# Two adaLN sequences on each core: matmuls on ones in the last layer norm, a table load in another place, and rewritten orders for four engines

## The chip, the cores and the metric

The kernel runs on all 8 cores of one Trainium2 chip. Each core takes 2 of the 16 sequences and exchanges nothing with the others. The metric is the device time of the slowest core, in microseconds (us).

## The reference, cut to what matters

Each of 16 sequences is 256 tokens of 128 numbers. A conditioning vector gives shifts, scales and gates (`sa, ca, ga, sb, cb, gb`). Then comes a causal attention of 16 heads, and behind it a block of two layers, each with a local attention of 8 heads and a gated MLP:

```python
h = _layernorm(x) * (1 + ca) + sa
x = x + ga * attn(h)                       # 16 heads, d_k 8, d_v 64, causal
h = _layernorm(x) * (1 + cb) + sb
for l in range(2):                         # inside the ffn block, on h
    q, k, v = split(shift_token(h) @ wqkv[l])
    q, k = rotary_xpos(l2norm(q) * qs[l], l2norm(k) * ks[l])
    h = h + local_attention(q, k, v) @ wo[l]     # windows of 64, 8 heads
    a, g = split(layernorm(shift_token(h)) @ w1[l] + b1[l])
    h = h + (a * gelu(g)) @ w2[l] + b2[l]
x = x + gb * h
```

`shift_token` moves half of the channels by one token.

## The kernel before, in words

**Tiling.** Everything lies transposed, channels on the 128 partitions and the 256 tokens of a sequence along the free axis. A core's two sequences are called S0 and S1. All matmuls are fp32, and the profile shows each of them as two passes (two MATMUL rows); only the matmuls of `warm` (L378) are bf16, on a tile of ones, with one pass each. They write bank `ps_v` and nobody reads what they write.

**Stages of a sequence.** `start` (norm 0, q and k of the causal attention), `values` (v), `enter` (output product `L539` and norm 1), and for both layers `qkv` (six products at L556, 8+8 transposes at L581 and L582 for each of 4 pieces) and `mlp` (output product L539, norm `2 + l`, three steps of two w1 products at L600, three w2 products at L606). Beside them run the heads' own chains: `scores` (L404 causal, L420 local), a masked minimum on VectorE (`maxima`, L791 and L806), exponentials on ScalarE (`exps`, L633 and L641), a reciprocal on VectorE, a multiplication on GpSimd (`norms`), a transpose on TensorE (`turns`, L435), a copy of it to SBUF (`keeps`, mostly VectorE L826), the product with v (`contexts`, L455 causal, L475 local) and its copy (`ctx_keeps`; VectorE L844 in the local attention). VectorE also does the sums of squares (L896) and the rotary products (L927, L272).

**A norm** goes TensorE `ln`: centring product (L484), ScalarE Square (L666), TensorE mean of squares (L489), ScalarE Ln (L669) and Exp (L671), VectorE multiplication (L850) and scale and shift (L858), and then the product that reads it.

**Tables of ScalarE.** Ln and Exp of one set (`natural_log_exp_and_others`) serve the whole program but for Gelu (L730), whose set is loaded ahead of the first Gelu of a piece. The last step of `mlp` on ScalarE is a written load of the exp-and-log set (L732), a step of its own in the order. Where no such load stands between a Gelu and a Ln, the compiler puts one ahead of the Ln and another ahead of the Exp.

**What sets the order.** Each engine's program is written as Python generators, one for each chain and one for each sequence. A string per engine in `ORDER` says, letter by letter, which generator takes its next step (`follow`, L101): `a` and `b` are S0 and S1, `s t v` scores, turns and contexts, `e k c` exponentials and copies on ScalarE, `m k r c x y` minima, copies, reciprocals, context copies and the rotary products of S0 and S1 on VectorE, `l n a b` tables, normalizations and keys on GpSimd. Within a generator the order never changes, and every engine works through its own list strictly in that order; semaphores do the rest. SyncE's queue has an order of its own, which is not in the table.

**Lines that the steps below touch.** `WARM` L50, `warm` L378, `ln` L481, `mlp` L587 and L723, `norm` steps L669 and L671. In the last layer of S1 (`spread`, L290) the w1 products have banks of their own, so that all six are issued at once; in every other piece the third w1 step waits for the first two Gelus (L598).

Of the kernel before, what the change touches and what calls it, by code (L numbers as in the profile page):

```python
# [33 lines left out]
DEPTH = 2  # L34
# [12 lines left out]
UW = INNER  # L47
ROWS = QG * DK

WARM = [16, 4, 14]  # L50

NSB = 2
QUAD = 4
# [25 lines left out]
def evac_by_vector(i):  # L79
# [3 lines left out]

ORDER = {
    "pe": (
        "aaaasaaasaatstbtbttvbtbstbtbtvtstbtbtstvtaaataatvtstaaatatvtstattvtatatabtbaatvatbatbavsbbbbababtsbb"
        "btbvtbbatbabvsbbaasatatvtabtabvabbaaabbaaabababbbbaabbabsbabbabstbtsbbvtsattvtaaatvatabvbabbabbaaabb"
        "bbabb"),
    "act": (
        "aaaaaaeeeaeeekabebeekecbbbbeeekebeeecebkeeeeckceeeakeeceaeekeeaaakacaacaaaaceababebbebbebbbbbbbbeeae"  # L90
        "aeaabbaaaaabbaaaabbabbbbeaabbebebebbeeeeaaabbbab"),
    "dve": (
        "aaammmmarammmmrrakkmkbmmrmkbrmkmkmrmbkrmkmmkmbrmrkmkmkrmrkmkrakmmmrkmkrmkmmakrrkakaaaakaxxxakxakxxxm"
        "xbrmbmmrbbkbrkbcbrkbyybyybkyyyycmmarmrkmrkarckkcaaababaaaaaxbbbxabaxxabbbxxxbbmxyybyrbmybmrmkyyyykrm"
        "mrckrmkrmkrckrakckacbaaabbabbbab"),
    "pool": (
        "nnnlnnnnlnnnlnnlnnnnaaaannnbbnbbnnnnaaaabbnbbnnnnnnn"),
}


# [51 lines left out]
def build(nc, xT_in, wmod_in, qk_in, wv_in, wo_a_in, wqkv_in, qks_in, wo_l_in, w1_in, w2_in, cols_in,  # L152
          masks_in, lnmats_in, tables_in, out):
    with ExitStack() as ctx:
# [147 lines left out]
        def at(s, n):  # L302

            return (D0[s if n else 0], D1[s if n else 0])
# [67 lines left out]
        def _(pe):  # L372
            mm = nc.tensor.matmul

            def need(name, s, k):
                pe.wait_ge(S[name][s], k)

            def warm(n):  # L378


                for _ in range(n):
                    mm(ps_v[:, 0:T], ones[:, 0:P], ones[:], start=True, stop=True)  # L382

            def modulation(dst, js):

                for j in js:
                    last = mm(dst[:, j * NS:(j + 1) * NS], wmod[:, j * D:(j + 1) * D], silu[:, 2, :], start=True, stop=True)
                last.then_inc(setup_pe, 1)

            pe.wait_ge(setup, 1)  # L390
            warm(WARM[0])

# [88 lines left out]
            def ln(s, n, src):  # L481

                xc, var = at(s, n)
                mm(xc[:, 0:T], centre, src, start=True, stop=True).then_inc(S["ln_xc"][s], 1)  # L484
                yield
                if (s, n) == (0, 0):
                    warm(WARM[1])
                need("ln_sq", s, n + 1)
                mm(var[:, 0:T], mean, sq[s][:], start=True, stop=True).then_inc(S["ln_var"][s], 1)  # L489
                if (s, n) == (0, 0):  # L490
                    pe.wait_ge(L["wmod_first"], 16)
                    pe.wait_ge(setup, 5)
                    modulation(mod_first, (0, 1))
                    warm(WARM[2])
                yield

            def start(s):
                if s:
                    need("v_sb", 0, 2 * NT)
                pe.wait_ge(L["lnmats"], 16)  # L500
                pe.wait_ge(L[f"xT{s}"], 16)
                yield from ln(s, 0, xT[:, s, :])
                need("ln_h", s, 1)
                pe.wait_ge(L["w_qk"], 16)
                for a, bank in enumerate((D1[0], D0[0])):
                    mm(bank[:, 0:T], w_qk[:, a * P:(a + 1) * P], hT[s][:], start=True, stop=True
                       ).then_inc(S["qk_ps"][s], 1)
                    yield
                if s == 0:
                    pe.wait_ge(L["wmod_rest"], 16)  # L510
                    modulation(mod_rest, range(2, 6))
                    yield
# [33 lines left out]
            def enter(s):  # L546
                yield from project(s, 0)
                need("res", s, 1)
                yield from ln(s, 1, x1T[s][:])
# [37 lines left out]
            def mlp(s, l):  # L587
                need("l_qkT", s, NU * (l + 1))
                yield from project(s, 1 + l)
                need("sh", s, 4 + 4 * l)  # L590
                yield from ln(s, 2 + l, hs[s][:])
                need("ln_h", s, 3 + l)
                pe.wait_ge(L["w_1"], 16)

                steps, result = mlp_places(s, l)
                for k, blocks in enumerate(steps):
                    if k == 2 and not spread(s, l):
                        need("gg", s, NHC * l + 2)  # L598
                    for g, c, place in blocks:
                        last = mm(place, w_1[:, l, g, c * P:(c + 1) * P], hT[s][:], start=True, stop=True)  # L600
                    last.then_inc(S["w1_ps"][s], 1)
                    yield
                pe.wait_ge(L["w_2"], 16)
                for c in range(NHC):
                    need("u", s, NHC * l + c + 1)
                    last = mm(result, w_2[:, l, c, :], u[s][:, c, :], start=(c == 0), stop=(c == NHC - 1))  # L606
                    if c == NHC - 1:
                        last.then_inc(S["w2_ps"][s], 1)
                    yield
# [421 lines left out]
```

## Time and profile before

| what | us |
|---|---|
| three runs: 180.03, 180.15, 180.41, median | 180.15 |
| the profiled execution, whole | 180.14 |
| its span, first to last instruction, slowest core (core 1) | 178.3 |
| around the span | 1.8 |
| spans of the eight cores | 175.9 to 178.3 |
| of these cores 0, 1 and 6, at a mean granted clock of 0.990 | 178.2, 178.3, 178.3 |
| S1's first qkv product of layer 0; of layer 1; its last centring product | 79.0; 126.85; 163.5 |
| TensorE busy on core 1 | 154.9 |
| VectorE busy | 130.3 |
| ScalarE busy | 127.6 |
| GpSimd busy | 55.9 |

The page describes one core, here core 1. A busy share is a mean over the whole span. A row of the timeline gives start and length in us, engine, line, operation, tiles, count, and in brackets how long the engine had been idle and on whose result it waited. Granted clock 1.00 is 2.4 GHz on TensorE, 0.50 is 1.2 GHz.

### The profile page before, as it was taken

The page shows a single profiled execution, that of the slowest core. Times are in us where ns is not written, and L with a number is a line of the kernel's source. Part 1 is how long each engine was busy: PE and PEld are TensorE (multiplying, and loading weights), DVE is VectorE, ACT ScalarE, POOL GpSimd, SP SyncE. Part 2 cuts the span into 40 slices and gives each one's busy share as a digit, 9 for nine tenths or more (in the row PEclk, how much of TensorE's full clock was granted, in tenths as well). Part 3 has the DMA queues.
Part 4 walks back from the last instruction along what each step waited for, and adds up shares of the span by engine and source line. Part 5 has one row for each costly group of instructions (what it writes and reads, how often), then busy time and mean ns, then how long its engine had stood idle before and what let it go on. Part 6 is the DMA issues. An engine that isn't in the chain of part 4 may idle for free.

```text
span 178.3 us, 3844 instructions; the slowest of 8 cores (175.9 to 178.3 us)
## 1 busy us (share of the span) xinstructions
PE 154.9 (87%) x1278; PEld 105.7 (59%) x1278; DVE 130.3 (73%) x494; ACT 127.6 (72%) x403; POOL 55.9 (31%) x82
## 2 busy tenths in 40 slices
PE   7988889999998999976979679897997597998593
PEld 5753565567664558852667468553664486875382
DVE  1349688775779599768899885566999999875343
ACT  3259799993799874669934967389778979526923
POOL 0003845765853622113520440002132525600000
PEclk9999999999999999999999999999999999999969
DMA  5999800000000002000020000000200200000001
GB/s 136 242 312 322 291 16 0 0 4 0 0 6 0 0 2 64 0 4 2 0 59 4 0 0 4 0 0 2 61 0 4 59 4 0 4 0 2 0 0 59
DMA packets 3251, 7.39 MB, mean 41 GB/s; under 512 B 544, under 2 KB 1696, under 8 KB 3104
## 3 DMA queue, kind: packets, MB, share of 16 engines
q1 hardware_dynamic: 2800, 6.63, 12.4%
q10 hardware_dynamic: 432, 0.53, 1.3%
q8 instruction: 10, 0.16, 0.4%
q14 instruction: 9, 0.07, 0.1%
HBM read 5.84 MB, written 0.26 MB: 34 GB/s over the span
## 4 chain that ended last, share of the span: by engine, by line
PE 59%; DVE 22%; ACT 11%; issue 5%; POOL 1%; DVEq 0%
PE ps_t L435 10%; PE ps_d L539 7%; PE ps_v L455 7%; DVE prob_local L806 6%; PE ps_d L556 5%; PE ps_d L600 5%; PE ps_v L475 4%; DVE probT L826 4%; PE ps_s L404 3%; PE ps_v L382 2%; DVE rot L927 2%; PE ps_d L581 2%; PE ps_d L522 2%; PE ps_d L582 2%; DVE ss L896 2%
## 5 line engine op out<-in xcount | busy, mean ns | idle before, releaser
L347 POOL TENSOR_TENSOR prob_causal<-prob_causal,inv_causal 128x256 f32<-128x256 f32 (+1 forms) x32 | 25.6, 826 | 30.7 <-DVE inv_causal L833 30.7
L826 DVE COPY probT<-ps_t 128x384 f32<-128x384 f32 (+1 forms) x40 | 24.3, 607 | 10.0 <-PE ps_t L435 9.9
L633 ACT ACTIVATE prob_causal<-prob_causal,nmx_causal 128x128 f32<-128x128 f32 x64 | 28.3, 447 | 1.2 <-DVE nmx_causal L791 1.2
L353 POOL TENSOR_TENSOR prob_local<-prob_local,inv_local 128x512 f32<-128x512 f32 x16 | 16.6, 1039 | 32.4 <-DVE inv_local L837 32.4
L641 ACT ACTIVATE prob_local<-prob_local,nmx_local 128x128 f32<-128x128 f32 x64 | 24.9, 393 | 2.3 <-DVE nmx_local L806 2.0
L556 PE MATMUL ps_d<-w_qkv,hs 128*128 128x512 f32 x48 | 24.2, 606 | 1.6 <-DVE hs L857 0.9
L363 POOL TENSOR_TENSOR raw<-raw,rn 128x256 f32<-128x256 f32 x16 | 9.5, 612 | 36.2 <-DVE rn L914 36.2
L435 PE MATMUL ps_t<-tables,prob_causal 128*128 128x128 f32 x96 | 16.7, 282 | 2.8 <-DVE probT L826 2.8
L435 PEld LDWEIGHTS ps_t<-tables,prob_causal 128*128 128x128 f32 x96 | 10.5, 140 | 14.2 <-issue 11.6
L806 DVE CUSTOM_DVE_ANT_0 prob_local<-ps_s,masks,rn 128x128 f32<-128x128 f32 x64 | 18.3, 346 | 0.9 <-PE ps_s L420 0.7
L581 PE MATMUL ps_d<-tables,rot 128*128 128x128 f32 x64 | 15.0, 276 | 1.0 <-DVE rot L272 0.9
L582 PE MATMUL ps_d<-tables,rot 128*128 128x128 f32 x64 | 14.8, 272 | 0.0
L719 ACT ACTIVATE qkT<-ps_d 128x512 f32<-128x512 f32 x16 | 9.4, 595 | 7.3 <-PE ps_d L582 7.3
L435 PE MATMUL ps_t<-tables,prob_local 128*128 128x128 f32 x64 | 10.1, 280 | 4.8 <-DVE probT L826 4.3
L600 PE MATMUL ps_d<-hT,w 128*128 128x256 f32 x42 | 11.8, 402 | 2.8 <-DVE hT L858 1.7
L927 DVE TENSOR_TENSOR rot<-raw,table 128x512 f32<-128x512 f32 x16 | 12.1, 758 | 0.7 <-POOL raw L363 0.7
L633 ACT ACTIVATION_READ_ACCUMULATOR prob_causal<-prob_causal,nmx_causal 128x1 f32 x64 | 12.3, 193 | 0.0
L641 ACT ACTIVATION_READ_ACCUMULATOR prob_local<-prob_local,nmx_local 128x1 f32 x64 | 12.2, 191 | 0.0
L556 PEld LDWEIGHTS ps_d<-w_qkv,hs 128*128 128x128 f32 x48 | 8.0, 189 | 7.1 <-issue 3.3
L455 PE MATMUL ps_v<-probT,rot 128*64 128x256 f32 (+1 forms) x128 | 12.2, 332 | 0.0
L697 ACT ACTIVATE squares<-ps_d 128x512 f32<-128x512 f32 x16 | 9.6, 600 | 3.5 <-PE ps_d L556 3.2
L791 DVE CUSTOM_DVE_ANT_0 prob_causal<-ps_s,masks 128x128 f32<-128x128 f32 (+1 forms) x32 | 9.9, 353 | 2.8 <-PE ps_d L404 2.8
(112 smaller groups left out, 338.4 us busy)
## 6 DMA issues: line engine op xcount, KB each, us to landing
w_qkv<-in_wqkv SPq DMA_DIRECT2D x1, 1536.0 KB, 13.6
vl<-vl SPq DMA_DIRECT2D x8, 128.0 KB, 2.3
w<-in_w SPq DMA_DIRECT2D x1, 768.0 KB, 15.4
w_v<-in_wv SPq DMA_DIRECT2D x1, 512.0 KB, 7.4
w_oa<-in_wo_a SPq DMA_DIRECT2D x1, 512.0 KB, 9.4
w_ol<-in_wo_l SPq DMA_DIRECT2D x1, 512.0 KB, 15.0
w<-in_w SPq DMA_DIRECT2D x1, 384.0 KB, 15.8
tables<-in_tables SPq DMA_DIRECT2D x1, 320.0 KB, 7.9
```

Source lines behind the costliest of these rows:

```text
L347: last = nc.gpsimd.tensor_tensor(p, p, inv[0][:, two, t:t + 1].broadcast_to(p.shape), ALU.mult)
L353: nc.gpsimd.tensor_tensor(p, p, inv[1][:, i % NR[1], :].rearrange("p (w b) -> p w b", b=1).broadcast_to(p.shape), ALU.mult).then_inc(norme ...
L435: last = nc.tensor.transpose(ps_t[:, b * P:(b + 1) * P], prob[m][:, i % NR[m], b * P:(b + 1) * P], ident)
L455: last = mm(ps_v[j * DV:(j + 1) * DV, cols], V[s][:, t, v:v + DV], probT[0][:, (c * QUAD + h) % NPT[0], of], start=t == 0, stop=t == 1)
L556: return mm(bank[s], hs[s][:, t * P:(t + 1) * P], w_qkv[:, l, c * UW:(c + 1) * UW], start=True, stop=True)
L581: mm(DB[n % 2][s][:, cols], rot1[s][:, n, cols], ident, start=j == 0, stop=False, is_transpose=True)
L582: last = mm(DB[n % 2][s][:, cols], rot2[s][:, n, cols], ident, start=False, stop=j == HL // 2 - 1, is_transpose=True)
L600: last = mm(place, w_1[:, l, g, c * P:(c + 1) * P], hT[s][:], start=True, stop=True)
L633: A(p[:, cols], p[:, cols], ACT.Exp, scale=-1.0, bias=nmx[0][:, slot, t:t + 1], accum_out=sums[0][:, slot, t:t + 1]).then_inc(exped, 1)
L641: A(p[:, cols], p[:, cols], ACT.Exp, scale=-1.0, bias=nmx[1][:, slot, b:b + 1], accum_out=sums[1][:, slot, b:b + 1]).then_inc(exped, 1)
L806: last = V_.tensor_tensor_reduce(out=prob[1][:, slot, b * P:(b + 1) * P], in0=ps_s[:, j, p * T + t * P:p * T + (t + 1) * P], in1=mask_loca ...
L826: V_.tensor_copy(probT[m][:, i % NPT[m], :], ps_t[:, 0:n]).then_inc(kept, 1)
```

## The change

1. `WARM` gets two more numbers, 3 and 12. In TensorE's `ln`, for S1 and its norm 3 (the last norm of the program), 3 matmuls on ones stand between the centring product and the mean of squares, and 12 behind the mean of squares.
2. The four strings of `ORDER` are new. The number of steps of each generator is the same.

```diff
-WARM = [16, 4, 14]
+WARM = [16, 4, 14, 3, 12]
...
 ORDER = {
     "pe": (
-        "aaaasaaasaatstbtbttvbtbstbtbtvtstbtbtstvtaaataatvtstaaatatvtstattvtatatabtbaatvatbatbavsbbbbababtsbb"
+        "aaaasasaatstatatbtbtstvtbbtvtstbtbtvtbbtsataaatvaaatasatattstaatatvtaatvatabtabtbbtsvtatavsbbbbtbtbv"
...
@@ ln, on TensorE
                 yield
                 if (s, n) == (0, 0):
                     warm(WARM[1])
+                elif s and n > DEPTH:
+                    warm(WARM[3])
                 need("ln_sq", s, n + 1)
                 mm(var[:, 0:T], mean, sq[s][:], start=True, stop=True).then_inc(S["ln_var"][s], 1)
                 if (s, n) == (0, 0):
...
                     warm(WARM[2])
+                elif s and n > DEPTH:
+                    warm(WARM[4])
                 yield
```

Lines behind L50 carry a number that is 2 or 4 higher in the changed file (L600 is L604 there, L730 is L734).

**ScalarE, the end of the program.** Names are tiles, with the sequence as their last digit; `rot10` and `rot11` are where Gelu writes. Before:

```order
L666 ACTIVATE sq0<-ps_d 128x256
L669 ACTIVATE rstd0<-ps_d,bias 128x256
L671 ACTIVATE rstd0<-rstd0 128x256
L730 ACT_TABLE_LOAD
L730 ACTIVATE rot10<-ps_d,cols 128x256 x3
L666 ACTIVATE sq1<-ps_d 128x256
L669 ACT_TABLE_LOAD
L669 ACTIVATE rstd1<-ps_d,bias 128x256
L671 ACT_TABLE_LOAD
L671 ACTIVATE rstd1<-rstd1 128x256
L730 ACT_TABLE_LOAD
L730 ACTIVATE rot11<-ps_d,cols 128x256 x3
```

Now:

```order
L670 ACTIVATE sq0<-ps_d 128x256
L673 ACTIVATE rstd0<-ps_d,bias 128x256
L675 ACTIVATE rstd0<-rstd0 128x256
L734 ACT_TABLE_LOAD
L734 ACTIVATE rot10<-ps_d,cols 128x256 x3
L736 ACT_TABLE_LOAD
L670 ACTIVATE sq1<-ps_d 128x256
L673 ACTIVATE rstd1<-ps_d,bias 128x256
L675 ACTIVATE rstd1<-rstd1 128x256
L734 ACT_TABLE_LOAD
L734 ACTIVATE rot11<-ps_d,cols 128x256 x3
L736 ACT_TABLE_LOAD
```

The written load of S0's `mlp` has moved from the very end to the place between S0's Gelu and S1's Square. The two loads ahead of S1's Ln and Exp are no longer there.

**TensorE, the end of the program.** `hs1`, `sq1`, `hT1` belong to S1's norm, `hT0` and `rot20` to S0's MLP. Before:

```order
L539 MATMUL ps_d<-ctxT1,w_ol 128x256
L600 MATMUL ps_d<-hT0,w_1 128x256 x2
L539 MATMUL ps_d<-ctxT1,w_ol 128x256 x2
L600 MATMUL ps_d<-hT0,w_1 128x256 x2
L484 MATMUL ps_d<-hs1,lnmats 128x256
L489 MATMUL ps_d<-sq1,lnmats 128x256
L600 MATMUL ps_d<-hT0,w_1 128x256 x2
L606 MATMUL ps_d<-rot20,w_2 128x256 x2
L600 MATMUL ps_d<-hT1,w_1 128x256 x2
```

Now:

```order
L604 MATMUL ps_d<-hT0,w_1 128x256 x2
L543 MATMUL ps_d<-ctxT1,w_ol 128x256 x2
L604 MATMUL ps_d<-hT0,w_1 128x256 x2
L484 MATMUL ps_d<-hs1,lnmats 128x256
L382 MATMUL ps_v<-ones 128x256 x3
L491 MATMUL ps_d<-sq1,lnmats 128x256
L382 MATMUL ps_v<-ones 128x256 x12
L610 MATMUL ps_d<-rot20,w_2 128x256 x2
L604 MATMUL ps_d<-hT1,w_1 128x256 x2
```

S0's last w1 products (`hT0`) now stand ahead of S1's norm, S1's last output products (`ctxT1`) behind S0's second w1 step, and the 3 and 12 matmuls on ones stand in the norm.

**VectorE, where S1's second layer begins** (`ss1<-squares1` is its first sum of squares; `rn0` marks the minima of S0's second layer, `rot10`, `rot20` its rotary products). Before:

```order
L272 TENSOR_TENSOR rot20<-raw0,table 128x512
L909 TENSOR_TENSOR rsq0<-rn0 128x16
L911 SCALAR_TENSOR_TENSOR rsq0<-ss0,rsq0 128x16
L914 SCALAR_TENSOR_TENSOR rn0<-rsq0,rn0 128x16
L896 TENSOR_REDUCE ss1<-squares1 128x8 x2
L902 TENSOR_SCALAR ss1<-ss1 128x16
L927 TENSOR_TENSOR rot10<-raw0,table 128x512
L272 TENSOR_TENSOR rot20<-raw0,table 128x512
L927 TENSOR_TENSOR rot10<-raw0,table 128x512
L909 TENSOR_TENSOR rsq1<-rn1 128x16
L911 SCALAR_TENSOR_TENSOR rsq1<-ss1,rsq1 128x16
L914 SCALAR_TENSOR_TENSOR rn1<-rsq1,rn1 128x16
```

Now:

```order
L841 RECIPROCAL inv_local<-sums_local 128x4
L810 ISA prob_local,nmx_local<-ps_s,masks,rn0 128x128
L810 ISA nmx_local 128x1
L810 ISA prob_local,nmx_local<-ps_s,masks,rn0 128x128
L810 ISA nmx_local 128x1
L810 ISA prob_local,nmx_local<-ps_s,masks,rn0 128x128
L810 ISA nmx_local 128x1
L810 ISA prob_local,nmx_local<-ps_s,masks,rn0 128x128
L810 ISA nmx_local 128x1
L841 RECIPROCAL inv_local<-sums_local 128x4
L900 TENSOR_REDUCE ss1<-squares1 128x8 x2
L906 TENSOR_SCALAR ss1<-ss1 128x16
```

Before, S0's rotary products of the second half (`rot10`, `rot20`) and all its minima stand behind the first sums of S1. Now three minima steps of S0 (of four minima each) and all its rotary products stand ahead of them. On TensorE the same shift puts three transposing pieces and both score steps of S0's second layer ahead of S1's first product `L556` of the second layer. Where S1's first layer begins, two turns (L435) and one context step (L475) of S0, with three copies L826, two reciprocals and one copy L844 on VectorE, now stand ahead of it. Everything else that stood ahead of these two places still does.

## Rows read from the trace of the kernel before

**Rows 1.** The page: busy time of the engines, its share, instructions.
```profile
PE 154.9 (87%) x1278; PEld 105.7 (59%) x1278; DVE 130.3 (73%) x494; ACT 127.6 (72%) x403; POOL 55.9 (31%) x82
```
**Rows 2.** Span and mean granted clock of two cores.
```profile
core 1: 178.3 us, clock 0.990
core 2: 176.9 us, clock 1.000
```
**Rows 3.** Core 1, busy time by engine in stretches; the clock behind them.
```profile
79.00:126.85 47.85, 40.70 (x313) 27.32 (x313) 37.51 (x122) 33.69 (x96) 10.82 (x13) 1.00 0.03 7
126.85:163.50 36.65, 32.08 (x355) 23.75 (x353) 32.46 (x123) 26.25 (x93) 11.87 (x14) 1.00 0.07 16
...
170.00:172.00 2.00, 2.00 (x7) 1.59 (x6) 0.39 (x1) 0.84 (x2) 0.00 (x0) 0.55 0.00 0
```
**Rows 4.** Timeline, TensorE: S1's first products of layer 0.
```profile
79.01 1.98 PE L556 MATMUL ps_d<-w_qkv,hs 128*128 128x512 f32 x4 [0.94 <-DVE hs L857]
```
**Rows 5.** Chain that ended last: start, time that a piece adds, work.
```profile
67.07 0.11 PE ps_d L581
...
71.03 1.03 PE ps_s L420 x32
...
99.36 0.19 DVE inv_local L837
...
117.88 0.86 PE ps_d L600 x4
...
131.64 0.60 DVE rot L927
...
147.04 0.27 DVE prob_local L806
...
155.06 0.44 PE ps_t L435 x4
155.49 1.05 PE ps_v L475 x24
```
**Rows 6.** Timeline, core 1, from S1's last norm to the end.
```profile
163.24 1.21 ACT L730 ACTIVATE rot<-ps_d,cols 128x256 f32<-128x256 f32 x3 [0.40 <-PE ps_d L600]
...
164.32 0.39 ACT L666 ACTIVATE sq<-ps_d 128x256 f32<-128x256 f32 x1
...
164.74 1.28 ACT L669 ACT_TABLE_LOAD   x1
...
164.77 0.70 PE L489 MATMUL ps_d<-sq,lnmats 128*128 128x256 f32 x2 [0.58 <-ACT sq L666]
...
165.31 1.03 PE L600 MATMUL ps_d<-hT,w 128*128 128x256 f32 x4
...
166.52 1.28 ACT L671 ACT_TABLE_LOAD   x1
...
167.82 0.42 ACT L671 ACTIVATE rstd<-rstd 128x256 f32<-128x256 f32 x1
...
169.27 1.18 PE L600 MATMUL ps_d<-hT,w 128*128 128x256 f32 x4 [1.66 <-DVE hT L858]
...
175.71 0.48 DVE L964 SCALAR_TENSOR_TENSOR xn<-ps_t,mods,rstd 128x256 f32<-128x256 f32 x1 [0.40 <-PE ps_t L606]
```
**Rows 7.** Timeline, core 1, TensorE: S0's last norm, without loads.
```profile
157.65 0.70 PE L489 MATMUL ps_d<-sq,lnmats 128*128 128x256 f32 x2
...
160.34 1.13 PE L600 MATMUL ps_d<-hT,w 128*128 128x256 f32 x4
```
**Rows 8.** Timeline, core 2: S1's last w1 products and the end.
```profile
169.51 1.13 PE L600 MATMUL ps_d<-hT,w 128*128 128x256 f32 x4 [1.66 <-DVE hT L858]
...
174.26 0.48 DVE L964 SCALAR_TENSOR_TENSOR xn<-ps_t,mods,rstd 128x256 f32<-128x256 f32 x1 [0.40 <-PE ps_t L606]
```
**Rows 9.** Matmuls on ones: 14 of norm 0 (timeline); all (line L382, ns shortest/median/longest).
```profile
7.16 1.69 PE L382 MATMUL ps_v<-ones 128*128 128x256 bf16 x14
...
L382 PE MATMUL ps_v<-ones x34: 269/421/421, 1.2 to 8.6; 128*128 128x256 bf16 x34
```

More of the change, by code:

```diff
@@ L85 @@
     "pe": (
-        "aaaasaaasaatstbtbttvbtbstbtbtvtstbtbtstvtaaataatvtstaaatatvtstattvtatatabtbaatvatbatbavsbbbbababtsbb"
-        "btbvtbbatbabvsbbaasatatvtabtabvabbaaabbaaabababbbbaabbabsbabbabstbtsbbvtsattvtaaatvatabvbabbabbaaabb"
+        "aaaasasaatstatatbtbtstvtbbtvtstbtbtvtbbtsataaatvaaatasatattstaatatvtaatvatabtabtbbtsvtatavsbbbbtbtbv"
+        "tbbatbvbaaabababbaasbbasataataatvatavbbbbababaabbsababbbsbbbbtbbbbtsbvtbtsvaataatavatbbtavabbabbaabb"
         "bbabb"),
     "act": (
-        "aaaaaaeeeaeeekabebeekecbbbbeeekebeeecebkeeeeckceeeakeeceaeekeeaaakacaacaaaaceababebbebbebbbbbbbbeeae"
-        "aeaabbaaaaabbaaaabbabbbbeaabbebebebbeeeeaaabbbab"),
+        "aaaaaaeeeeeekaeeeaebkbeeecbbbkebceebkeecebeeekceeaeaekeeaaaaeckaeaeacaeaakecaaecebbebbbbbbabbabbaabb"
+        "eeeeaaaaaababaaabbaaeebbbbbbbbebbebebeeeaaaabbbb"),
     "dve": (
-        "aaammmmarammmmrrakkmkbmmrmkbrmkmkmrmbkrmkmmkmbrmrkmkmkrmrkmkrakmmmrkmkrmkmmakrrkakaaaakaxxxakxakxxxm"
-        "xbrmbmmrbbkbrkbcbrkbyybyybkyyyycmmarmrkmrkarckkcaaababaaaaaxbbbxabaxxabbbxxxbbmxyybyrbmybmrmkyyyykrm"
-        "mrckrmkrmkrckrakckacbaaabbabbbab"),
+        "aaammmmarmmmmrarkmmkrakmmrkmkbkmbrmmkrkkmmrbmkmbkrmkmmrmrakmmkrmkmarkmrakamakmamaxxxrkakaxakxxrkmxkx"
+        "rkmmrbkmrkbrckbkbbcbbaybybyybayyyymamaarmmrkarrkakacakacabxxaxaxbaxxxbxmbbmbrmrbbbmbbbybyyybkyrykmyr"
+        "ykrmckmrcmkakrrckakcabaaabbbbbab"),
     "pool": (
-        "nnnlnnnnlnnnlnnlnnnnaaaannnbbnbbnnnnaaaabbnbbnnnnnnn"),
+        "nnnnlnlnnnnlnnlnnnaananannnnbbbbnnnnaaaannbbbnbnnnnn"),
 }
```

## The prediction

> **What bounds the kernel now.** I read the page first [rows 1]. TensorE is busy for 154.9 of a span of 178.3 us, VectorE for 130.3 and ScalarE for 127.6: no engine is full, so the time is made of stretches with different limits. The next view is that of the cores [rows 2]. Core 1, and two more like it, takes 178.3 us at a mean granted clock of 0.990; core 2, the slowest of the others, takes 176.9 at 1.000. Same program, 1.4 us apart.
>
> In stretches [rows 3], cut at S1's first products of layer 0 and layer 1 and at its last centring product, 126.85 to 163.5 is VectorE's: 32.46 of 36.65 us. In 79 to 126.85 TensorE has 40.70 of 47.85 us and VectorE 37.51, so there is room in both. At 170 to 172 us TensorE's granted clock is 0.55, that is, the 1.2 GHz level for nearly all of it. The timeline shows why the end is slow [rows 6]: S1's Square begins at 164.32, then ScalarE loads a table for Ln (1.28 us) and another for Exp (1.28), the result reaches the w1 products only at 169.27, TensorE has then been idle for 1.66 us, and the clock is low right behind that.
>
> The sum is made against the profiled execution, 180.14 us whole with a span of 178.3; the median of the three runs is 180.15, the same.
>
> **Part 1, the table load.** S0's last norm shows what a norm takes where the tables fit: from its mean-of-squares product at 157.65 to its w1 products at 160.34, 2.69 us [rows 7]. S1's takes 169.27 - 164.77 = 4.50 us [rows 6]. The two loads cost 1.81 us there. The change puts one load of 1.28 ahead of the Square in their place. It can begin when S0's Gelus end, at 163.24 + 1.21 = 164.45, and ends at 165.73; the Square then starts at 165.75 instead of 164.32, the mean of squares, 0.45 behind it as before, at 166.20, and S1's w1 products 2.71 later (part 2), at 168.91. That is 0.36 earlier. In addition S0's second w1 step no longer stands behind S1's two output products; the Gelus waited 0.40 for it after their table was in [rows 6], and with that they begin 0.40 earlier: 0.76 in all. S0's third w1 step (0.86 for 4 passes [rows 5]) has moved ahead of S1's centring product, but it follows two Gelus, ends under the load, and costs nothing; without the load as cover it would cost its 0.86. The bounds are 0.3 (Gelus no earlier) and 1.8 (S1's Square comes so late that the load lies under a wait). I take **-0.5**.
>
> A load's own price is read from row to row: the second load runs from 166.52 to 167.80 and Exp starts at 167.82 [rows 6]. The Trainium skill, ScalarE: Activation LUTs, section "What ACT_TABLE_LOAD costs", gives 1283 ns for the load and about 1380 ns of drain with it for every switch. By that the one load saved would be worth 1.38 us more; the rows agree with the first figure and show 0.02 us in place of the second, so it stays a small rival.
>
> **Part 2, the matmuls on ones.** 14 of them take 1.69 us and the shortest single one 0.269 [rows 9], so they follow each other by (1.69 - 0.27) / 13 = 0.11 us. Three are 0.33 us and stand in a wait of 0.58 for the Square [rows 6]: free. Twelve are 1.31 us. From the mean of squares to S1's w1 products TensorE then needs 0.54 (164.77 to 165.31 [rows 6]) + 1.31 + 0.86 for S0's two w2 products of 4 passes (priced like 4 passes of L600 [rows 5]) = 2.71 us, and the norm needs 2.69 [rows 7]. They tie; the cost is 0.02. If the norm were quicker, or the passes slower, the surplus would come on top one for one. What it buys: TensorE has no hole ahead of S1's last w1 products. The price of the low clock is read from two cores. From these products to the last VectorE instruction core 1 takes 175.71 - 169.27 = 6.44 us and core 2 takes 174.26 - 169.51 = 4.75 [rows 6, 8], 1.69 less. But the slowest core counts, and core 2 without any fall had 176.9 [rows 2]: 178.3 - 176.9 = 1.4. The bounds are 0 (the clock falls all the same) and 1.7. I take **-1.4**.
>
> **Part 3, the orders.** The rewritten lists let S0 run further ahead of S1. Two places measure it, S1's first product of its first and second layer, at 79.01 [rows 4] and at 126.85, where the stretches are cut [rows 3].
> - Ahead of the first now stand two turns (0.44 each) and one context step (1.05) of S0 [rows 5]: 1.93 us of TensorE. TensorE had a hole of 0.94 there [rows 4]. So it comes 1.0 later.
> - Ahead of the second now stand three transposing pieces (8 passes of 0.11 = 0.88 each) and two score steps (1.03 each) [rows 5], 4.70 us; 1.93 of the other place no longer count here, so the stretch between the two gets 2.8 us more. Taken one for one: 2.8 later. The bound below is 0, since TensorE has 7 us of holes there and VectorE 10 [rows 3].
> - VectorE loses from the stretch behind it 4 rotary products (0.60), 12 minima (0.27) and two reciprocals (0.19), 6.0 us in all, and gets S0's two residual steps, which stood behind S1's last residual, at under 0.48 each, the last row of [rows 6]: 5.1 less, where it is busy for 89% [rows 3, 5]. One for one: 5.1 earlier. The bound on the other side is 0, if S1's own chain of steps sets this stretch.
>
> The sum is 1.0 + 2.8 - 5.1 = **-1.3**, with ends at -4.1 and +3.8. I take the value between because all three terms have a full engine or a measured hole behind them, and neither end has. GpSimd (56 of 178 us busy [rows 1]) changes place in its lists as well and has room for it; the SyncE queue's own order is the same, and each shifted copy of v is still asked for many steps ahead of its reader. The reshuffling inside the causal stage I price at nothing: everything that stood ahead of S1's first layer still does.
>
> **Sum:** 180.14 - 0.5 - 1.4 - 1.3 = 176.94, so **176.9 us**.
>
> **The rivals.**
> - *The middle swallows the added work.* The holes between the two places take the 2.8 us. Then the orders give 1.0 - 5.1 = -4.1, and 180.14 - 4.1 - 1.9 = 174.1 us. For it: the holes of rows 3. Against it: holes are waits of a chain, not free time. 0.13.
> - *The clock falls anyway*, at this gap or at another that the new lists open, on at least one of eight cores. Then part 2 gives nothing: 178.3 us. For it: core 2 kept its clock behind the same hole of 1.66 us [rows 8], so a fall depends on more than the hole. Against: with 12 matmuls the hole is gone. 0.10.
> - *S1's chain sets the last stretch* (the slower side). S1's second layer begins 1.0 + 2.8 = 3.8 us later, at about 130.6; from there it must run its products, rotary products, scores and eight score blocks in sequence, and if the 36.65 us of that stretch are this chain's waits, taking S0's work out of VectorE gives nothing back. 180.14 + 3.8 - 1.9 = 182.0 us. It decides from where the stretch shrinks by less than 1.9 us. Against: VectorE at 32.46 of 36.65. 0.11.
> - *A load costs its drain too* (the rule of ScalarE: Activation LUTs in the Trainium skill). What it would do is take 1.38 us more off S1's norm: 175.6 us. The rows show no such time. 0.02.
> - That the written load does not reach the Ln is excluded by the built list: no load stands between S1's Square and its w1 wait.
>
> **How the numbers follow.** The forecast has 0.64, and its own range is 175.6 to 178.2. The range for 8 in 10 goes down to the first rival, 174.1, and up to 179.2, which is the clock's fall with the load at its small end and half of the orders' term (180.14 - 0.3 - 0.65). It leaves out the slow rival and its neighbours. A measurement of this kernel can tell about 0.2% from no change, 0.36 us. All but the slow rival give faster, 0.89; 0.03 of that I put within 0.2%, for cases between 179.2 and 180.5. So faster 0.86, same 0.03, slower 0.11.
>
> **What would show it.** Right: no core with a granted clock under 1 between S1's last norm and its last w2 product; TensorE without a hole ahead of S1's last w1 products; one load between S0's Gelus and S1's Square, and 2.7 us from mean of squares to w1 products; S1's first product of layer 0 at about 80.0, of layer 1 at about 130.6, and its last norm's centring product at about 162, against 163.5. Wrong: the first product of layer 1 at 130.6 or later with the last centring product more than 34.7 us behind it (36.65 less 1.9), a core at the 1.2 GHz level near 168 us, or ScalarE's Square of S1 waiting for something other than the load.

## The result and the profile after

| | before | after |
|---|---|---|
| median | 180.14 us (180.03 to 180.41) | 178.32 us (177.88 to 178.41) |
| ratio to before, 95% interval | | 0.990 (0.9875 to 0.9922) |
| profiled execution, whole; span of its slowest core | 180.14; 178.3 | 178.41; 176.6 |
| spans of the cores | 175.9 to 178.3 | 173.5 to 176.6 |

The change is 1% faster. The forecast was 176.9, so 1.4 us of it did not come. Some executions of the kernels below were in a slower state (e1 once 196.3 us, with one die's cores at a granted clock of 0.82 to 0.84), and the medians leave these out. The first view to read is that of the cores (span, mean granted clock), after:

```profile
core 0: 173.5 us, clock 0.999
core 1: 174.4 us, clock 0.990
core 2: 174.7 us, clock 0.990
core 3: 175.8 us, clock 0.981
core 4: 176.4 us, clock 0.981
core 5: 174.5 us, clock 0.990
core 6: 175.8 us, clock 0.981
core 7: 176.6 us, clock 0.981
```

Before, three cores stood at 0.990 and the others at 0.998 to 1.000. Now seven stand at 0.990 or 0.981, and core 0 alone shows what the change does at full clock; its clock reads below 1.00 only in the last half microsecond, behind its last w2 product. The page of core 7 (busy time and instructions; granted clock in 40 slices of the span) says where the others lose theirs:

```profile
PE 159.8 (90%) x1293; PEld 107.2 (61%) x1293; DVE 130.2 (74%) x494; ACT 126.2 (71%) x402; POOL 56.6 (32%) x82
...
PEclk9995699999999999999999999999999999999999
```

VectorE is as busy as it was, ScalarE has one load less (402 instructions, 126.2 us), TensorE 15 matmuls more and 4.9 us more of busy time [rows 1]. Most of these are neither the 15 matmuls (1.6 us) nor other work, but the same matmuls at a lower clock: slices 4 and 5 are at 0.5 and 0.6, and no slice at the end is, where before 170 to 172 us stood at 0.55 [rows 3]. TensorE's timeline of core 7 there:

```profile
12.16 1.05 PE L387 MATMUL ps_v<-silu,wmod 128*128 128x2 f32 x8
14.87 0.58 PE L404 MATMUL ps_s<-raw 32*128 32x128 f32 x2 [1.65 <-DVE nmx_causal L795]
...
16.46 3.78 PE L526 MATMUL ps_d<-w_v,hT 128*128 128x512 f32 x4
```

and the stretches of core 7 (busy time of the five engines, granted clock, DMA share, GB/s):

```profile
12.00:14.00 2.00, 1.22 (x15) 0.97 (x8) 1.59 (x11) 0.91 (x5) 0.00 (x0) 0.96 1.03 328
14.00:16.00 2.00, 1.13 (x16) 0.97 (x16) 1.79 (x13) 2.00 (x10) 0.00 (x0) 0.50 0.97 319
16.00:18.00 2.00, 2.00 (x10) 0.84 (x3) 1.43 (x12) 1.44 (x7) 1.61 (x2) 0.50 0.92 288
18.00:20.00 2.00, 2.00 (x3) 0.57 (x2) 0.99 (x7) 1.13 (x6) 0.93 (x2) 0.50 0.91 292
```

The new TensorE list puts S0's second score step (L404) ahead of its first v products (L526). The score step waits for VectorE's minima, TensorE idles for 1.65 us with products behind it that could have run, and its clock is at the 1.2 GHz level from 14 to 20 us: four v passes take 3.78 us. Core 0 has the same hole and keeps its clock; the same four take 1.98. The clock does not follow the hole at a fixed distance. On core 3 (first row below, half a microsecond with TensorE's busy time, its granted clock, and DMA) it falls at about 12.8 us, 0.3 behind the start of the hole; on core 1 (second row) at about 14.8, 1.1 behind its end:

```profile
12.50:13.00 0.50, 0.03 (x1) 0.80 1.02 328
```
```profile
14.50:15.00 0.50, 0.50 (x5) 0.84 1.05 270
```

So the hole's length alone does not say when the clock falls. The rows of core 0 at full clock, the v products first and then the places that the prediction named:

```profile
15.04 1.98 PE L526 MATMUL ps_d<-w_v,hT 128*128 128x512 f32 x4
...
81.52 0.70 PE L560 MATMUL ps_d<-w_qkv,hs 128*128 128x512 f32 x1
...
129.38 1.12 PE L560 MATMUL ps_d<-w_qkv,hs 128*128 128x512 f32 x2
...
162.25 0.70 PE L484 MATMUL ps_d<-hs,lnmats 128*128 128x256 f32 x2
...
163.43 0.70 PE L491 MATMUL ps_d<-sq,lnmats 128*128 128x256 f32 x2
163.96 1.47 PE L382 MATMUL ps_v<-ones 128*128 128x256 bf16 x12
...
166.14 1.11 PE L604 MATMUL ps_d<-hT,w 128*128 128x256 f32 x4
...
170.86 0.48 DVE L968 SCALAR_TENSOR_TENSOR xn<-ps_t,mods,rstd 128x256 f32<-128x256 f32 x1 [0.40 <-PE ps_t L610]
```

On core 7 the product of 81.52 starts at 84.62, 3.10 later than on core 0, and its span ends 3.1 later (176.6 against 173.5). Core 7 had begun its first q and k product 0.69 later (9.55 against 8.86), so 2.4 of the 3.1 come between there and 84.62. From the first q and k product to S1's last centring product core 0 takes 153.39 us and the seven others 154.6 to 155.9: the fall costs a core 1.2 to 2.5 us. Nothing behind gives any of it back. Next, ScalarE on core 0 around S1's last norm:

```profile
160.26 1.21 ACT L734 ACTIVATE rot<-ps_d,cols 128x256 f32<-128x256 f32 x3 [0.79 <-PE ps_d L604]
161.49 1.28 ACT L736 ACT_TABLE_LOAD   x1
162.99 0.38 ACT L670 ACTIVATE sq<-ps_d 128x256 f32<-128x256 f32 x1 [0.22 <-PE ps_d L484]
```

The load is over at 162.77 and the Square still waits 0.22 us for its centring product: the load costs nothing. From centring to S1's w1 products it is 166.14 - 162.25 = 3.89 us, where core 1 of before took 169.27 - 163.49 = 5.78 [rows 6; 163.5 for the centring product in the table of before].

### The profile page after: what moved, and what is told of

The parts are those of the page before. It is cut to its first block, busy times and chain, and to the rows that moved or that the text cites. A ratio compares the mean times of both kernels' runs of the same rounds, so it can differ in the third digit from the quotient of the medians.

```text
span 176.6 us, 3873 instructions; the slowest of 8 cores (173.5 to 176.6 us)
## 1 busy us (share of the span) xinstructions
PE 159.8 (90%) x1293; PEld 107.2 (61%) x1293; DVE 130.2 (74%) x494; ACT 126.2 (71%) x402; POOL 56.6 (32%) x82
## 4 chain that ended last, share of the span: by engine, by line
PE 65%; DVE 19%; ACT 8%; issue 3%; DMA 2%; POOL 1%; DVEq 0%; ACTq 0%
PE ps_d L560 10%; PE ps_t L435 10%; PE ps_v L455 7%; PE ps_d L543 6%; PE ps_s L404 4%; PE ps_d L526 4%; PE ps_d L604 4%; PE ps_v L475 4%; DVE prob_local L810 4%; PE ps_s L420 3%; PE ps_d L484 3%; DMA lnmats<-in_lnmats 2%; DVE rot L272 2%; PE ps_d L585 2%; DVE rot L931 2%
## 5 line engine op out<-in xcount | busy, mean ns | idle before, releaser
L353 POOL TENSOR_TENSOR prob_local<-prob_local,inv_local 128x512 f32<-128x512 f32 x16 | 17.3, 1084 | 35.3 <-DVE inv_local L841 35.2
L435 PEld LDWEIGHTS ps_t<-tables,prob_causal 128*128 128x128 f32 x96 | 11.2, 143 | 12.5 <-issue 11.1
L435 PE MATMUL ps_t<-tables,prob_causal 128*128 128x128 f32 x96 | 16.8, 285 | 1.1 <-DVE probT L830 1.0
L586 PE MATMUL ps_d<-tables,rot 128*128 128x128 f32 x64 | 14.8, 273 | 0.0
L585 PEld LDWEIGHTS ps_d<-tables,rot 128*128 128x128 f32 x64 | 9.0, 140 | 6.1 <-issue 6.0
L900 DVE TENSOR_REDUCE ss<-squares 128x8 f32<-128x512 f32 x16 | 10.9, 680 | 1.8 <-ACT squares L701 1.7
L435 PE MATMUL ps_t<-tables,prob_local 128*128 128x128 f32 x64 | 9.9, 278 | 2.3 <-POOL prob_local L353 1.9
## 6 DMA issues: line engine op xcount, KB each, us to landing
w_qkv<-in_wqkv SPq DMA_DIRECT2D x1, 1536.0 KB, 12.8
```

What stands on the lines that cost most here:

```text
L353: nc.gpsimd.tensor_tensor(p, p, inv[1][:, i % NR[1], :].rearrange("p (w b) -> p w b", b=1).broadcast_to(p.shape), ALU.mult).then_inc(norme ...
L435: last = nc.tensor.transpose(ps_t[:, b * P:(b + 1) * P], prob[m][:, i % NR[m], b * P:(b + 1) * P], ident)
L585: mm(DB[n % 2][s][:, cols], rot1[s][:, n, cols], ident, start=j == 0, stop=False, is_transpose=True)
L586: last = mm(DB[n % 2][s][:, cols], rot2[s][:, n, cols], ident, start=False, stop=j == HL // 2 - 1, is_transpose=True)
```

## The experiments

Twelve kernels ran, each beside the kernel before on the same chip. Matmuls on ones write what nobody reads, and no variant leaves out a part of the computation.

| label | kernel | median us | ratio (95%) |
|---|---|---|---|
| e3_before_warm | before + ones | 178.79 | 0.9927 (0.9913 to 0.9942) |
| e4_before_table | before + load ahead of Square | 179.63 | 0.9974 (0.9964 to 0.9985) |
| e5_before_both | before + ones + load | 181.21 | 1.0056 (1.0041 to 1.0070) |
| e13_before_tail | e5 + two letters moved | 178.39 | 0.9901 (0.9887 to 0.9915) |
| e14_orders_alone | after - ones, old place of the load | 181.52 | 1.0069 (1.0045 to 1.0094) |
| e6_after_oldload | after, old place of the load | 180.03 | 0.9989 (0.9980 to 0.9999) |
| e1_head | after + v products first | 177.47 | 0.9846 (0.9826 to 0.9865) |
| e2_head_nowarm | e1 - ones | 176.80 | 0.9821 (0.9805 to 0.9838) |
| e7_after_fill | after + 15 ones in the early hole | 176.95 | 0.9822 (0.9806 to 0.9839) |
| e9_fill_nowarm | e7 - ones of the last norm | 176.94 | 0.9821 (0.9805 to 0.9837) |
| **e11_fill_mid** | e7 + 15 ones in a second hole | **175.43** | 0.9742 (0.9729 to 0.9756) |
| e12_fill_mid_nowarm | e11 - ones of the last norm | 176.17 | 0.9783 (0.9769 to 0.9797) |

### Is it the early hole?

The theory is that the early fall costs what is missing, and that it goes with the hole; the rival, that slow matmuls in the head cost nothing by the end; with e7 comes a second one, that mending this hole moves the fall to the next. **e1_head** moves the score step behind two v steps, one letter of TensorE's list:

```diff
-        "aaaasasaatstatatbtbtstvtbbtvtstbtbtvtbbtsataaatvaaatasatattstaatatvtaatvatabtabtbbtsvtatavsbbbbtbtbv"
+        "aaaasaaaststatatbtbtstvtbbtvtstbtbtvtbbtsataaatvaaatasatattstaatatvtaatvatabtabtbbtsvtatavsbbbbtbtbv"
```

> The changed kernel with one letter of TensorE's order moved: S0's first two v products stand ahead of the second score step again, as in the kernel before, and fill the hole of 1.65 us at 13 to 15 us. Theory (the clock falls in that hole on seven of eight cores and costs up to 2.4 us): no core at the 1.2 GHz level before 30 us, spans 173.5 to 174.4, time 175.6. Rival (the causal stage is bound by ScalarE, so slow matmuls at 14 to 21 us cost nothing by the end, and the cores differ for another reason): 178.3, spans still up to 176.6.

It came out between the two, at 177.47. On core 5 the hole is gone from its place and has opened again ahead of the first turn, which waits for GpSimd; behind it the clock reads 0.52:

```profile
16.69 0.52 PE L435 MATMUL ps_t<-tables,prob_causal 128*128 128x128 f32 x3 [1.95 <-POOL prob_causal L347]
```
```profile
18.00:20.00 2.00, 2.00 (x9) 1.21 (x6) 0.92 (x4) 1.96 (x9) 2.00 (x3) 0.52 1.00 295
```

The head falls on three of eight cores now (3, 5 and 6) instead of seven. Core 4 fell elsewhere, behind a hole in S1's second layer, where TensorE waits for rotary products and the clock then reads 0.50 at 140 to 142 us:

```profile
138.17 0.30 PE L585 MATMUL ps_d<-tables,rot 128*128 128x128 f32 x1 [1.79 <-DVE rot L272]
```

**e7_after_fill** leaves the order of the change alone and fills the early hole:

```diff
-WARM = [16, 4, 14, 3, 12]
+WARM = [16, 4, 14, 3, 12, 15]
@@ start, on TensorE, behind modulation(mod_rest, ...)
+                    pe.wait_ge(setup, MODS[0])
+                    warm(WARM[5], ps_t)
```

> The changed kernel with 15 more matmuls on ones (bank ps_t) behind the modulation of S0, ahead of the second score step, where TensorE idles for 1.65 us; orders and the rest as changed. Theory (the early fall of the clock is that hole's): no core at the 1.2 GHz level before 30 us, spans 173.5 to 174.4 but for a core that falls at 140 us, time 175.9. Rival (filling one hole moves the fall to the next, as e1_head did): spans up to 175.5, 177.3. Rival 2 (the slow head costs nothing): 178.3.

No core falls in the head any more, core 3 reading 1.00 from 12 to 22 us with 15 ones in the hole; but cores 0, 3 and 7 now fall in the middle, core 3 at 140 to 142 us, and their spans are 174.9 to 175.1 against 172.7 to 173.4 of the others:

```profile
12.46 1.80 PE L382 MATMUL ps_t<-ones 128*128 128x256 bf16 x15
```
```profile
12.00:22.00 10.00, 9.66 (x73) 5.41 (x72) 8.95 (x54) 9.53 (x40) 5.30 (x7) 1.00 0.92 305
...
140.00:142.00 2.00, 2.00 (x17) 1.67 (x19) 1.67 (x5) 1.07 (x4) 1.11 (x2) 0.50 0.00 0
```

The fall in the head goes with its hole, and the time, 176.95 for 175.9 expected, is nearer to the rival by which the fall moves on (177.3). The second hole is not new: all eight cores of the change have it, at 1.79 us (1.78 on core 1). None fell there in the profiled execution. Over the traces of the change, e1, e2, e6, e7, e9 and e14, which all have this second hole, 30 cores fell in the head and none of them in the middle; of the 26 that kept their clock in the head 7 fell in the middle. **e11_fill_mid** fills the second as well:

```diff
@@ qkv, on TensorE, ahead of the transposes
+                    if (s, l, n) == (1, 1, 0):
+                        warm(15)
                     need("l_rot", s, 2 * k + 2)
```

> As e7_after_fill, with 15 more matmuls on ones (bank ps_v) ahead of the first transposes of S1's second layer, where TensorE idles for 1.79 us at 136 us and three of eight cores fell in e7_after_fill. Theory (what is left over 173.9 us of span in e7_after_fill is that fall): no core at the 1.2 GHz level between 10 us and the end, spans 172.7 to 173.9, time 175.8. Rival (the fall moves on to the next hole, or the matmuls hold the chain up): 177 or more.

175.43 us (175.38 to 175.53), with no fall ahead of the end on any core: spans 172.8 to 173.6. On core 3 the ones fill the second hole and the transposes follow at once:

```profile
136.30 1.81 PE L382 MATMUL ps_v<-ones 128*128 128x256 bf16 x15 [0.19 <-ACT raw L706]
137.95 0.27 PE L589 MATMUL ps_d<-tables,rot 128*128 128x128 f32 x1
```

This kernel is 2.6% faster than the one before and 1.6% faster than the change (175.43 / 178.32, the latter against its own runs of before). It is the best of all.

### What is the load's move worth?

**e4_before_table** moves the load alone, in the old orders; **e6_after_oldload** moves it back in the new ones:

```diff
@@ e4: ORDER["act"], its end
-        "aeaabbaaaaabbaaaabbabbbbeaabbebebebbeeeeaaabbbab"),
+        "aeaabbaaaaabbaaaabbabbbbeaabbebebebbeeeeaaaabbbb"),
@@ e6: ORDER["act"], its end
-        "eeeeaaaaaababaaabbaaeebbbbbbbbebbebebeeeaaaabbbb"),
+        "eeeeaaaaaababaaabbaaeebbbbbbbbebbebebeeeaaabbbab"),
```

> The kernel before with the written load ahead of S1's Square alone; no matmuls on ones in the last norm, all other orders as before. Reading of e5_before_both: the load ahead keeps S1's Square back by 1.3 us, and there the 12 matmuls on ones then kept S0's last w1 products, and VectorE behind them, back. Without them S1's last w1 products come 0 to 0.4 us earlier than before; TensorE has a hole of 2 us ahead of the mean of squares, so the clock falls as before or on more cores: 179.7 to 180.3. If the load by itself were what cost e5_before_both 2.4 us against e3_before_warm: 181 or more.

> The changed kernel with the written load of S0 back behind S1's Gelu, so that Ln and Exp of S1's last norm each load a table again. By the prediction's step 1.28 to 1.81 us later at S1's last w1 products less what the load ahead of the Square costs; the profile after shows ScalarE waiting 0.22 for S1's centring product behind the load, so the load there is wholly hidden: +1.8, 180.1. Rival (the prediction's 0.5): 178.8.

e4 gains 0.5 us, e6 loses 1.7 against the change. The rows say why the same move is worth so differently. ScalarE in e4, core 0:

```profile
162.71 1.20 ACT L730 ACTIVATE rot<-ps_d,cols 128x256 f32<-128x256 f32 x3 [0.40 <-PE ps_d L600]
...
163.93 1.28 ACT L732 ACT_TABLE_LOAD   x1
...
165.23 0.38 ACT L666 ACTIVATE sq<-ps_d 128x256 f32<-128x256 f32 x1
```

and in e6, core 0:

```profile
163.44 0.38 ACT L670 ACTIVATE sq<-ps_d 128x256 f32<-128x256 f32 x1 [1.52 <-PE ps_d L484]
163.84 1.28 ACT L673 ACT_TABLE_LOAD   x1
165.13 0.47 ACT L673 ACTIVATE rstd<-ps_d,bias 128x256 f32<-128x256 f32 x1
165.62 1.28 ACT L675 ACT_TABLE_LOAD   x1
166.92 0.42 ACT L675 ACTIVATE rstd<-rstd 128x256 f32<-128x256 f32 x1
```

In the old orders the Square waits for nothing but the load, which is on the path. In the new ones it has 1.52 us to wait for its centring product, and a load of 1.28 lies inside that wait with 0.24 left, as it does in the change with 0.22. The new orders brought S0's last Gelus 2.98 us forward (163.24 [rows 6] to 160.26) and S1's centring product only 1.24 (163.49 to 162.25).

In e6 the Ln starts at 165.13, 0.01 us behind the end of its load, and the load of Exp's table ends at 166.90 with the Exp at 166.92. By the Trainium skill, ScalarE: Activation LUTs, section "What ACT_TABLE_LOAD costs", about 1380 ns of drain come with each switch beside the 1283 ns of the load; the rows agree with the load and show no room for the drain.

**e5_before_both** puts load and ones together into the old orders (the edits of e3 and e4):

> The kernel before with the matmuls on ones and with the written load moved ahead of S1's Square in ScalarE's order; all other orders as before. By the prediction's part 1 without the 0.40 of the earlier w1 step: 0.36 less than e3_before_warm, 178.3. Rival (the load was worth its whole 1.81 us): 176.9. Other rival (the load ahead of the Square delays what the removal of two loads gives): 178.7 or more.

It missed by 2.9 us, and was slower than before. Some 1.2 of that is a fall of the clock: an execution without it took 180.02. TensorE, ScalarE and VectorE of core 3, which kept its clock:

```profile
163.86 1.28 ACT L736 ACT_TABLE_LOAD   x1
...
165.59 0.70 PE L491 MATMUL ps_d<-sq,lnmats 128*128 128x256 f32 x2 [1.67 <-ACT sq L670]
...
166.12 1.47 PE L382 MATMUL ps_v<-ones 128*128 128x256 bf16 x12
...
166.83 0.42 ACT L675 ACTIVATE rstd<-rstd 128x256 f32<-128x256 f32 x1
...
167.43 1.03 PE L604 MATMUL ps_d<-hT,w 128*128 128x256 f32 x4
...
168.50 0.48 DVE L961 SCALAR_TENSOR_TENSOR rot<-ps_d,cols,rot 128x256 f32<-128x256 f32 x1 [4.07 <-PE ps_d L604]
168.90 0.41 DVE L854 TENSOR_TENSOR xn<-ps_d,rstd 128x256 f32<-128x256 f32 x1
```

S1's Exp is done at 167.25, but in VectorE's list the norm's multiplication (L854) stands behind an `a * gelu` of S0 (L961), this needs S0's third w1 step (L604), and that stands on TensorE behind the 12 ones. Those ones are no longer in a wait of the norm; they are in the path of S0 and through it of S1. In addition the load opens a hole of 1.67 us ahead of the mean of squares, and the clock fell on cores 0, 5 and 7 (0.990, spans 179.4). **e13_before_tail** moves just the two letters, as the change has them:

```diff
@@ ORDER["pe"], second string: S0's third w1 step ahead of S1's norm
-        "btbvtbbatbabvsbbaasatatvtabtabvabbaaabbaaabababbbbaabbabsbabbabstbtsbbvtsattvtaaatvatabvbabbabbaaabb"
+        "btbvtbbatbabvsbbaasatatvtabtabvabbaaabbaaabababbbbaabbabsbabbabstbtsbbvtsattvtaaatvatabvbabbaabbaabb"
@@ ORDER["dve"], third string: S0's third a * gelu ahead of S1's norm
-        "mrckrmkrmkrckrakckacbaaabbabbbab"),
+        "mrckrmkrmkrckrakckacbaaaabbbbbab"),
```

> e5_before_both (the kernel before, matmuls on ones, written load ahead of S1's Square) with S0's third w1 step ahead of S1's last norm on TensorE and S0's third u product ahead of it on VectorE, as the change has them. Reading of e5_before_both: its 2.4 us against e3_before_warm came from these two standing behind the 12 matmuls on ones and behind the hole that the load opened. Theory: no fall, S1's last w1 products 0.36 us earlier than e3_before_warm (178.79), 178.4. Rival (the load ahead of the Square costs 1.3 us whatever the order, until S1 comes late by itself): 179.5 or more.

178.39, as expected: 0.4 less than the ones alone (e3). On core 4 its load ends at 166.13 and the Square starts at 166.15. That is the load's worth as long as it is on the path.

### What are the ones worth?

**e3_before_warm** puts them alone into the kernel before:

```diff
-WARM = [16, 4, 14]
+WARM = [16, 4, 14, 3, 12]
@@ ln, on TensorE: the two elif branches of the change
```

> The kernel before with the 3 and 12 matmuls on ones alone, its orders and its loads unchanged. Theory: the fall at 170 us goes on all cores, the slowest core ends as core 2 did, 180.15 - 1.4 = 178.7. Rival (the fall comes anyway, since with two loads the norm leaves a hole even behind 12 matmuls): 180.1.

178.79: no fall, and the 1.3 us of it. **e2**, **e9** and **e12** are e1, e7 and e11 with WARM's fourth and fifth number set to 0:

> As e1_head, and without the 3 and 12 matmuls on ones in S1's last norm. If these matmuls are what keeps the clock up at the end: a hole of about 1.3 us ahead of S1's last w1 products, the 1.2 GHz level behind it on some cores, 1.7 us more than e1_head on them, 177.3. Rival (with the new order and one load less the hole is short enough by itself): as e1_head, 175.6.

> As e7_after_fill and without the 3 and 12 matmuls on ones in S1's last norm. By e2_head_nowarm against e1_head, with the new order and the load ahead of the Square these 15 matmuls neither cost nor save: within 0.4 us of e7_after_fill, 175.9. If they hold the clock: a fall at 165 to 170 us on some cores and 177.5.

> As e11_fill_mid and without the change's own 3 and 12 matmuls on ones in S1's last norm. If they do nothing under the new order (e9_fill_nowarm against e7_after_fill): within 0.3 us of e11_fill_mid, 175.8. If they are needed once everything else is cured: a fall behind 165 us on some cores, 177.5.

**e14_orders_alone** takes the ones out of e6:

> The changed kernel without its 15 matmuls on ones and with the written load of S0 back at the end of ScalarE's list: the new orders of TensorE, VectorE and GpSimd, and of ScalarE up to that load, alone. Theory: a core without any fall ends at 175.4 as in e6_after_oldload; nearly all cores fall at 12 to 20 us, and those that fall at the end as well, behind the hole ahead of S1's last w1 products, take 1.7 us more than in e6_after_oldload (180.03): 180.0 to 181.7, that is, the orders alone give nothing or lose. Rival (the prediction's -1.3 for the orders with the clock as it was): 178.8.

TensorE ahead of S1's last w1 products, in e14 (core 1), e9 (core 1) and e12 (core 7):

```profile
166.16 0.70 PE L491 MATMUL ps_d<-sq,lnmats 128*128 128x256 f32 x2 [0.47 <-ACT sq L670]
...
170.66 2.08 PE L604 MATMUL ps_d<-hT,w 128*128 128x256 f32 x4 [2.93 <-DVE hT L862]
```
```profile
165.77 1.13 PE L606 MATMUL ps_d<-hT,w 128*128 128x256 f32 x4 [1.13 <-DVE hT L864]
```
```profile
166.60 1.13 PE L608 MATMUL ps_d<-hT,w 128*128 128x256 f32 x4 [1.12 <-DVE hT L866]
```

With the loads inside the norm the hole is 2.93 us and the products behind it run at half speed (2.08 against 1.13), on all eight cores; with the ones (e6) it is 1.62 and no core falls there, and they gain 181.52 - 180.03 = 1.5 us. With the load moved out the hole is 1.12, the products are at full clock without any ones, and the ones gain nothing between e7 and e9 (176.95, 176.94).

Two pairs disagree with that. Between e1 and e2 the ones lose 0.67: e2 came out at 176.80, between the 177.3 and the 175.6 of its two expectations. Both kernels lose cores in the head, and e1's repeated runs had cores at 0.981, of which no trace is kept. Between e11 and e12 they seem to gain 0.74, where within 0.3 was expected. The rows show no such work. Core 3 of e11 and core 0 of e12 both begin their first q and k product at 8.87 and S1's last centring product at 162.27, reach the w1 products at 166.15 and 166.13, and have spans of 173.6. The slowest core of e12, core 7, needs the same 153.40 us from the one to the other; it began 0.47 later, which is the 0.4 us of its span (174.0 against 173.6). The rest lies around the span, 2.1 against 1.8. Why all four runs of e12 begin a core later or take longer around the span stays open; in the norm itself the ones do nothing there.

## Why the prediction was right or wrong

The range of 174.1 to 179.2 and the direction held; the likeliest case, 175.6 to 178.2, did not come. By its own steps, with core 0 for the work and the other cores for the clock:

| step | predicted | measured |
|---|---|---|
| S1's first product of layer 0 | +1.0 (80.0) | +2.5 (81.52) |
| stretch to that of layer 1 | +2.8 | 0.0 (47.86 against 47.85) |
| stretch to the last centring product | -5.1 | -3.8 (32.87 against 36.64) |
| orders, sum | -1.3 | -1.24 |
| from centring to S1's w1 (part 1) | -0.5 | -1.89 |
| clock at the end (part 2) | -1.4 | -1.3 (e3), no fall; on one core 4.72 (166.14 to 170.86) against 6.44, -1.7 |
| clock in the head, core 7 | 0 | +2.4 |
| later start of core 7 than of core 0 | 0 | +0.7 |

- **The step that failed** is the sentence "The reshuffling inside the causal stage I price at nothing: everything that stood ahead of S1's first layer still does." That is true of the work and false of the waits: a score step ahead of the v products makes a hole of 1.65 us, and seven cores lost their clock in it or just behind it. With the other terms as core 0 measured them the sum is 180.14 - 1.24 - 1.89 - 1.72 = 175.3, which is core 0's span of 173.5 with the 1.8 around it. The profiled execution took 178.4, 3.1 more: 2.4 of it are the fall on core 7, and 0.7 is that core's later start. Filling the early hole brings only 1.4 (e7), since cores then fall in the middle; with both filled it is 175.43 (e11).
- **Part 1 was undersized**, -0.5 where -1.9 came, a little past its upper bound of 1.8. The bound had its condition right ("S1's Square comes so late that the load lies under a wait"); the sum kept the distance from Gelu to Square of before, though part 3 moves exactly this. In the old orders the step measures 0.4 to 0.5 (e13, e4), as computed. The price of a load and the 2.7 us of a norm without loads (163.43 to 166.14) were right.
- **Part 2**: 2.71 us of TensorE work against 2.69 of the norm, the tie, was right: with the ones the w1 products start 2.71 behind the mean of squares, without them 2.69 (e9: 163.08 to 165.77). The 1.4 is right for the kernel before (e3). But it is not the ones' share of the change: once the load has left the norm, the hole is 1.12 and they are hardly needed. Two parts of the change mend the same hole, and the sum gave the whole of it to the ones.
- **Part 3** came out at -1.24 by errors that cancel, which is luck. The work that it moved was counted right: ahead of layer 0 TensorE has 572 passes against 540, and the 32 more are the 8 of the two turns and the 24 of the context step; between the layers it is busy for 43.5 us against 40.7, and in the last stretch VectorE for 27.4 against 32.5. What it costs was not. Ahead of layer 0 TensorE is busy for 3.2 us more (67.91 against 64.71 from 8.9 us on), where 1.93 had been counted; the rows of the turns and of the context step themselves give 2.3 of it, and why the same passes are busy for 0.9 more stays open. Between the layers the added work fits into holes, as the first rival had it. The last stretch gives back 3.8 where VectorE was relieved of 5.1.
- **The rivals.** "The clock falls anyway, at this gap or at another that the new lists open" gave 178.3 at a chance of 0.10. Its second condition is what came: another gap took the clock. Its working did not hold, as part 2 kept its gain at the end; its time matches by luck, since a larger fall met a larger gain. "The middle swallows the added work" is right for its stretch and wrong in its sum. "S1's chain sets the last stretch" is out: the stretch shrank by 3.8, more than its 1.9. The drain rival is out by the rows of e6.
- **The signs.** The clock between S1's last norm and its last w2 product, the closed hole, the single load and the 2.7 us of the norm came as named. S1's products came at 81.5 and 129.4 for 80.0 and 130.6, and one sign of being wrong came too: the Square waits for its centring product and not for the load. A clock of 1 was asked for only at the end of the program, so no sign could catch the fall in the head.

The parts one after the other, all measured: before 180.1; new orders alone 181.5 (+1.4, e14); with the ones 180.0 (-1.5, e6); with the load moved 178.3 (-1.7); with the early hole filled 176.95 (-1.4, e7); with the middle one filled 175.4 (-1.5, e11). The new orders, for which most of the diff stands, lose time by themselves and gain it only with their holes covered. What they are worth then is read against e13, the old orders with ones, load and the two letters, also without a fall: 178.39 against 175.43, 3.0 us.

## What to carry to other kernels

Price a new order by the holes that it opens as well as by the work that it moves: for TensorE, whose clock can fall, list the steps that now stand ahead of ready work and wait for another engine, from the first microseconds on. Fall by fall, look at all cores, since one fallen core of eight sets the time, and fill or reorder every such hole, since mending one shows the next. A load, or a filler of matmuls, is free only inside a wait: read what stands behind it in all the lists (e5 lost 2.8 us on two letters), and let the wait, not its own length, be its price.

## What the runs showed of the hardware

- The same hole takes the clock of some cores and not of others, in one execution of the same program: 1.65 us of idle time at 13 us, seven of eight cores; 1.95 at 15 us in e1, three; the 1.79 of S1's second layer, one each in e1 and e2, three in e7 and two in e9; the 1.66 of before, three. Ahead of the last w1 products a hole of 2.93 took all eight (e14), one of 1.62 behind the ones none (e6), one of 1.12 none (e9, e12).
- Which cores fall goes in part with when they begin. Before, those whose first q and k product starts at 8.87 to 8.95 fell, those at 8.17 to 8.61 and at 9.22 did not; in the middle of e7 those at 8.94 to 9.02 fell, those at 8.07 to 8.72 did not. In e9 two began at 8.87, and one of them fell. Why is not shown.
- A fall cost a core 1.2 to 2.5 us in the head of the change, where TensorE has v products to do; 1.3 in the middle (e7, from the first q and k product to S1's last centring product 154.69 on core 0 against 153.40 on core 2); 1.7 at the end before, of which the kernel's time shows 1.4, as the slowest core without a fall had begun 0.3 later.
- Fifteen bf16 matmuls on ones take 1.80 us and are enough to keep the clock at 1.00 through each of the two holes.
